# Graph attention on eight cores: rounding by DMA, adjacency in halves, another split of the flags

### Which function is being tuned?

```python
h_prime = (x @ weight.T).reshape(n, 4, 32)
C = alpha_src[None, :, :] + alpha_dst[:, None, :]       # per pair of nodes and head
tau = adj_t * exp(maximum(0.2 * C, C))
z = einsum('mnh,nhf->mhf', adj_t * tau / tau.sum(axis=1, keepdims=True), h_prime)
out = layernorm(x + z.reshape(n, 128) + bias)
```

### Which lines change?

ScalarE's `high_parts` becomes a casting DMA on GpSimd's queue, issued among the adjacency transfers. Each of these is split in two halves, and each half waits for a certain number of ScalarE's flags, which are now counted singly, where the whole waited for a packed unit. From unit 4 on VectorE makes three of eight flags in every unit; before, it made four in every fourth one. The four products that spread the target terms are placed behind chunks 1 to 4 where they stood together before chunk 2.

```diff
-    DBC_BEFORE = 2
+    DBC_AFTER = [1, 2, 3, 4]
-    ADJ_LEAD = 3
+    ADJ_LEAD = 4
     def vector_pairs(k):
-        return PAIRS[:4] if k % 4 == 3 else PAIRS[:3]
+        return PAIRS[:3]
+    def signs_up_to(k):
+        return sum(len(scalar_pairs(i)) for i in range(EARLY_UNITS, k + 1))
...
             for c in range(CHUNKS):
-                if c == DBC_BEFORE:
-                    for i in range(4):
-                        spread_target(i)
...
+                if c in DBC_AFTER:
+                    spread_target(DBC_AFTER.index(c))
...
                 for j, h in scalar_pairs(k):
-                    last = sign(k, j, h)
-                last.then_inc(signs_ready, 1)
+                    sign(k, j, h).then_inc(signs_ready, 1)
...
-            def high_parts(n):
-                if n >= NV:
-                    act.wait_ge(units_done, (n - NV + 1) * CU)
-                act.wait_ge(f_ready, n)
-                nc.scalar.copy(vals[:, n % NV, :, 0, :],
-                               fbuf[:, n % NF, :, :, :].rearrange("p (t h) k v -> p t (h k v)", t=CH)).then_inc(hi_ready, 1)
...
             def pack(k, heads):
-                dve.wait_ge(a_loaded[k], 16)
+                dve.wait_ge(a_loaded[k], 16 * UT)
...
-                    dve.wait_ge(signs_ready, k - EARLY_UNITS + 1)
+                    dve.wait_ge(signs_ready, signs_up_to(k))
...
-                dve.wait_ge(hi_ready, n)
+                dve.wait_ge(hi_ready, 16 * n)
...
-            def load(u):
-                pool.dma_start(adj_unit(u), adj[u]).then_inc(a_loaded[u], 16)
+            def load(u, j):
+                pool.dma_start(adj_unit(u)[:, j, :], adj[u][:, j, :]).then_inc(a_loaded[u], 16)
...
+            def high_parts(n):
+                if n >= NV:
+                    pool.wait_ge(units_done, (n - NV + 1) * CU)
+                pool.wait_ge(f_ready, n)
+                pool.dma_start(vals[:, n % NV, :, 0, :],
+                               fbuf[:, n % NF, :, :, :].rearrange("p (t h) k v -> p t (h k v)", t=CH)).then_inc(hi_ready, 16)
+
+            high_parts(1)
             for u in range(ADJ_OWN, UNITS):
                 if u - ADJ_OWN >= ADJ_RING:
-                    pool.wait_ge(units_done, u - ADJ_OWN - ADJ_RING + ADJ_OWN + 1)
-                pool.wait_ge(masks_ready, u - ADJ_LEAD)
-                load(u)
+                    pool.wait_ge(units_done, u - ADJ_RING + 1)
+                for j in range(UT):
+                    k = u - ADJ_LEAD
+                    if k < EARLY_UNITS:
+                        pool.wait_ge(early_signed, 2 * (k + 1) * HEADS // 2 + 2 * j - 2)
+                    else:
+                        pool.wait_ge(signs_ready, signs_up_to(k - 1) + 1 + 2 * j)
+                    load(u, j)
+                if u % CU == 0:
+                    high_parts(u // CU)
+            for n in range(UNITS // CU, CHUNKS):
+                high_parts(n)
```

More of the change, by code:

```diff
@@ L399, in _ @@
                                tiles[:, :, 0:ROW]).then_inc(h_copied, 1)
-                if n == 2 * DBC_BEFORE - 1:
+                if n == 2 * DBC_AFTER[1] + 1:
                     copy_target(0)
@@ L439, in _ @@
             early_sign(2, 3)
-            high_parts(1)
             early_sign(3, 0)
@@ L444, in _ @@
             early_sign(3, 3)
-            high_parts(2)
             for k in range(EARLY_UNITS, UNITS):
                 signs(k)
-                if k % CU == 0 and k // CU + 1 < CHUNKS:
-                    high_parts(k // CU + 1)
                 if k == WEIGHTS_AT + 1:
@@ L536, in _ @@
                     loads += 1
-                if c == DBC_BEFORE:
+                if c == DBC_AFTER[3] + 1:
                     copy_target(1)
```

### What does the profiler show before the change?

The page is one execution under the profiler, slowest core; times in us unless marked ns, Lnnn a source line. Parts: engine busy times, 40 slices in busy tenths (PEclk is TensorE's granted clock), DMA queues, the critical chain, the costliest instruction groups (busy, mean ns, idle before and its releaser), DMA issues.

```text
span 262.8 us, 11379 instructions; the slowest of 8 cores (248.8 to 262.8 us)
## 1 busy us (share of the span) xinstructions
PE 235.4 (90%) x5321; PEld 227.1 (86%) x5321; DVE 215.0 (82%) x287; ACT 192.6 (73%) x225; POOL 32.6 (12%) x50
## 2 busy tenths in 40 slices
PE   8899889859997988999889999986999999999960
PEld 8599469859997988989889899986999999999960
DVE  2669899999999999999999999889686873302784
ACT  2488797799797999999996959795949899000230
POOL 2012012000010000102232251110000000000111
PEclk9988888886888888888888888889799999999996
DMA  6999989945555748555465855547250000000001
GB/s 129 302 303 68 79 63 68 74 36 42 42 43 41 56 35 71 43 50 46 40 51 45 72 41 46 42 42 57 31 42 2 5 2 5 2 5 2 22 24 40
DMA packets 8671, 14.55 MB, mean 55 GB/s; under 512 B 944, under 2 KB 3248, under 8 KB 8624
## 3 DMA queue, kind: packets, MB, share of 16 engines
q0 software_dynamic: 4608, 8.39, 42.2%
q1 hardware_dynamic: 3872, 5.31, 7.2%
q10 hardware_dynamic: 144, 0.13, 0.1%
HBM read 38.47 MB, written 0.52 MB: 148 GB/s over the span
## 4 chain that ended last, share of the span: by engine, by line
PE 68%; issue 5%; DVE 5%; POOL 0%; POOLq 0%; ACT 0%
PE ps L323 46%; PE ps L316 23%; DVE mask L522 1%; DVE mask L501 1%; POOL rstd L798 0%; DVE vals L603 0%; DVE fbuf L609 0%; DVE stats L716 0%; DVE y L710 0%; DVE y L703 0%; DVE hp L693 0%; POOLq L88 0%; DVE mv L723 0%; DVE hp L680 0%; DVE hp L686 0%
## 5 line engine op out<-in xcount | busy, mean ns | idle before, releaser
L323 PE MATMUL ps<-vals,mask 128*128 128x66 f16 x4096 | 203.3, 199 | 10.4 <-issue 10.4
L323 PEld LDWEIGHTS ps<-vals,mask 128*128 128x128 fp8e4 x4096 | 186.6, 101 | 11.2 <-issue 11.2
L377 ACT ACTIVATE mask<-d_bc,s_all 128x1024 fp8e4<-128x1024 f32 x149 | 157.3, 1135 | 0.0
L316 PE MATMUL ps<-vals,x_all 128*128 128x132 f16 x896 | 132.1, 231 | 0.9 <-issue 0.9
L522 DVE SCALAR_TENSOR_TENSOR mask<-mask,x_all 128x2048 int32<-128x2048 int32 x28 | 64.1, 2289 | 14.7 <-ACT mask L377 14.7
L501 DVE TENSOR_SCALAR mask<-d_bc,neg_s 128x1024 fp8e4<-128x1024 f32 x107 | 74.2, 749 | 0.0
L316 PEld LDWEIGHTS ps<-vals,x_all 128*128 128x128 fp8e4 x896 | 59.3, 100 | 1.7 <-issue 1.7
L777 POOL DMA_DIRECT2D x_all<-in_adj x28 | 24.6, 879 | 136.1 <-DVE mask L522 122.2
L423 ACT CAST vals<-fbuf 128x1056 f16<-128x1056 f32 x15 | 16.1, 1071 | 23.2 <-PE ps L323 15.9
L316 PE MATMUL ps<-vals,adj_own 128*128 128x132 f16 x128 | 19.1, 241 | 3.5 <-DVE mask L522 3.5
L457 ACT ACTIVATE hp<-ps 128x132 f32<-128x132 f32 x8 | 2.2, 281 | 24.9 <-PE ps L301 24.9
(11 more groups left out here) (76 smaller groups left out, 60.9 us busy)
## 6 DMA issues: line engine op xcount, KB each, us to landing
x_all<-in_adj POOLq DMA_DIRECT2D x28, 256.0 KB, 6.6
x_all<-in_xT SPq DMA_DIRECT2D x6, 512.0 KB, 10.1
x_all<-in_xT SPq DMA_DIRECT2D x4, 256.0 KB, 9.0
adj_own<-in_adj POOLq DMA_DIRECT2D x4, 256.0 KB, 11.9
x_res<-in_x_own SPq DMA_DIRECT2D x1, 512.0 KB, 13.0
out<-y SPq DMA_DIRECT2D x3, 128.0 KB, 1.8
w_in<-in_weights ACTq DMA_DIRECT2D x1, 128.0 KB, 2.6
out<-y SPq DMA_DIRECT2D x2, 64.0 KB, 1.5
```

Source lines behind the costliest of these rows:

```text
L316: nc.tensor.matmul(all_sums(b).rearrange("p (h v) -> p h v", h=HEADS), adj_unit(k)[:, j, b * P:(b + 1) * P], values(k, j)[:, part, :].rear ...
L323: last = nc.tensor.matmul(ps[:, b, h * PW:(h + 1) * PW], mask8[:, k % NMASK, h, j, b * P:(b + 1) * P], values(k, j)[:, part, h * PW:(h + 1 ...
L377: return nc.scalar.activation(mask8[:, k % NMASK, h, j, :], d_bc[:, h, :], ACT.Sign, bias=s_all[:, at:at + 1], saturate=False)
```

### What were the times without the change?

| | us |
|---|---|
| median of 3 runs | 261.64 (261.39 to 262.82) |
| profiled execution, its own time | 264.56 |
| its span on the slowest core (core 4) | 262.8 |
| spans of cores 0 to 7 | 258.9, 251.1, 248.8, 259.0, 262.8, 256.0, 260.1, 249.0 |
| TensorE busy on core 4 | 235.4 (90%) |
| VectorE busy | 215.0 (82%) |
| ScalarE busy | 192.6 (73%) |
| GpSimd busy | 32.6 (12%) |
| HBM read | 38.47 MB |

### What happened to the run time?

Change in run time: +6.7%.

| | before | after |
|---|---|---|
| median, us | 262.23 (4 runs, 261.39 to 263.1) | 279.92 (4 runs, 278.22 to 290.11) |
| ratio after/before, 95% interval | | 1.0671 [1.0613, 1.0729] |
| profiled execution, us | 264.56 | 279.12 |
| its span on the slowest core | 262.8 (core 4) | 277.4 (core 5) |
| TensorE / VectorE / ScalarE / GpSimd busy, us | 235.4 / 215.0 / 192.6 / 32.6 | 225.4 / 211.1 / 184.5 / 57.4 |

The kernel is slower by 6.7%, though ScalarE and VectorE both have less to do. One caution: some runs are disturbed, and so is the profiled execution of before (six of its eight cores ran TensorE at a mean granted clock of 0.86 to 0.87, all cores of after at 0.93 to 0.95), so the ratios here leave disturbed runs out, medians do not, and spans and TensorE's busy time are not compared across these two profiles.

What follows compares the result with a forecast made beforehand. TensorE was taken to bound the kernel from about 44 us on. From 261.6 us, minus 2 (ramp wait), plus 2 (late subtraction), minus 3.5 (pauses) gave 258 us, with a range of 252 to 270 us.

Steps and rivals of the forecast that it cites:

- The pauses: TensorE's unexplained issue pauses, 10.4 us in all: halves shorten each adjacency burst and take a third off, 3.5 us.
- The hidden cast: After the ramp, a rounding transfer has over 8 us until its values are needed, so its landing stays hidden.
- The landing time: Rounding as a transfer of 0.54 MB: estimated to land 4 to 5 us after its issue.
- The ramp: Before 60 us: ScalarE's gain shortens TensorE's 3.5 us wait by 2 us; the first looped chunk's late subtraction adds 2 us.
- The other side: Casts add DMA traffic, instruction fetches are caught more often, pauses double: 272 us; slower by over 0.5% got chance 0.39.

### Why was the prediction wrong?

The forecast was 258 us, a gain; the kernel took 279.92 us against 262.23 (ratio 1.0671).

**The main cause.** The rounding was put on GpSimd's queue, which also issues the adjacency. Taking casts and their waits off GpSimd, with the rest of the change kept, gives 258.65 us: the whole loss sits here, some 20.5 us by the ratios to the kernel before (1.0671 and 0.9891). Two costs were priced alone. First, GpSimd works in order, so each cast's wait for its chunk holds back four half transfers, which then start together; with ScalarE rounding and these waits alone left on GpSimd the kernel is 8.9 us slower than without them (ratios 1.0232 and 0.9891). Second, the casts are traffic: issued into a tile that nobody reads, in a kernel whose halves are spread where they can be, they cost 4.9 us (1.0292 against 1.0104). The other 6.7 us, of casts and bursts together and of values that land late, were not priced one by one.

The traces show where the time goes, as means over the eight cores of the change and of the same kernel with the rounding back on ScalarE. Pauses of TensorE that end just after an instruction transfer has landed are 25.5 us against 14.8; its waits for packed flags are 7.6 us against 3.1; and it runs at half clock for 21.3 us against 2.6. An estimate for the clock: ten products took 0.66 us at half clock and 0.36 us at full, and of the time at half clock 18.6 and 2.4 us lie outside pauses, so some 7 us are lost. Together that is 22 to 23 us, and the mean span of a core rose by 23.3 us (273.6 against 250.3).

**The pauses: minus 3.5 us forecast, the step that failed.** The sum took a third off TensorE's pauses of 10.4 us, because halves would make each burst of adjacency shorter. I had the right suspect, instruction transfers behind adjacency transfers, but took "in halves" to mean shorter bursts. The code orders them otherwise: a cast stands behind the halves of every second unit in one in-order queue, and its wait is the last to end, not the flags'. Bursts became longer, four halves and a cast instead of one unit, and the pauses on the slowest core rose from 10.4 to 22.6 us on the flag products. Even where the halves are spread, with rounding on ScalarE, nothing is seen of a gain from halving: the same 8.39 MB go in 9216 packets where they went in 4608, the queue holds the DMA engines for 53.4% of the span where it held 42.2%, and pauses of 14.8 us a core that end with an instruction transfer remain. The 10.4 us themselves came from a core with a mean granted clock of 0.87; the two cores of the kernel before at 0.96 and 0.97 paused for 15.6 and 8.1 us. So no run shows that halving shortens the pauses.

**The hidden cast: "over 8 us until it is needed" failed too.** The landing time was right: 4 to 5 us estimated, 4.4 us measured (the median). But I counted from the moment the values are made, and the cast is issued only when GpSimd gets to it and TensorE has freed the place: a cast issued at 124.03 us was waited for until 128.70 us. VectorE waited 25.1 us in ten chunks. In time, casts that are used cost 2.0 us more than casts that nobody reads, within the noise; in the traces TensorE's waits for flags are 8.3 us a core with used casts and 5.5 with unread ones.

**The ramp: minus 2 and plus 2 us.** Before 60 us, ScalarE's gain was to shorten TensorE's wait for flags by 2 us, and the late landing to cost 2 us. The subtraction did start 2.7 us late, and the delay came through whole: the pack behind it released TensorE at 52.30 us where it did so at 49.60. The gain was not seen; TensorE's wait for flags rose from 3.5 to 6.6 us. And the sum had no term for the adjacency that GpSimd held back for 13.51 us at this point, which left the DMA engines at 0.57 up to 60 us and at 0.99 from 60 to 100 (0.85 and 0.77 with the rounding on ScalarE and no such wait).

**The other side.** I named a mechanism for a slower kernel, more traffic and pauses that double, to 272 us. It came true and was too small, because it counted traffic alone, neither the held-back queue nor the clock: TensorE's granted clock went to 0.5 after long pauses.

What is left open: which of the halves, the three compares and the moved target products makes the remainder 1.1% faster was not tried, nor whole units in place of halves with the casts on GpSimd.

### What carries over to other kernels?

Before moving work onto a queue that issues transfers, write down that queue's waits in order and ask which ends last: one late wait turns the transfers behind it into a burst, and what was meant to be spread is not. Before splitting a transfer, look at its packets: here halves doubled their number for the same bytes and landed hardly sooner (5.8 us after the issue, 6.6 for the whole). For a program as long as TensorE's here, count its instructions as DMA traffic with a deadline, and read "issue" pauses beside the instruction queue's packets. A cast that saves 1.07 us on an engine with time to spare bought nothing, while its 264 KB transfer fell on the resource that the busiest engine depends on.

### What did the runs show of the hardware?

- TensorE ran dry when a 16 KB instruction transfer came late: a distance of 9.97 us between two, against 3.9 to 5.1 us when the software queue was idle, went with a pause of 4.97 us. The Trainium skill, "Runtime: NRT & Kernel Launch", section "Instruction fetch mechanics", says that instructions are fetched in 16 KiB blocks over a DMA queue of the engine's own; the trace agrees (41 transfers, 0.67 MB). The Trainium skill calls the cost of crossing a block mostly hidden; here the pauses that end with such a transfer were 25.5 us a core in the change, and 14.8 us with the rounding on ScalarE.
- An adjacency transfer of 256 KB landed 6.6 us after its issue (kernel before), one of 128 KB hardly sooner, after 5.8 us, with twice the packets in all, 9216 against 4608 (rounding on ScalarE in both; medians).
- Long pauses were followed by the lower clock: on core 5 the records show the granted clock at 0.5, the lower level (1.2 GHz), for 3.4 us from 84.7 us on, as the pause from 79.83 to 84.99 us ended, and for 6.8 us from 50.6 us on, in the pause from 47.13 to 52.30 us.
